# Product-key experts: picking the best pairs' indices with bf16 one-hots and a copy of the indices spread by ScalarE

**Profile.** How to read it: one execution, slowest core, us unless ns; L and a number is a source line. 1 busy time by engine, 2 the same in 40 slices (tenths; PEclk the granted TensorE clock), 3 DMA queues, 4 the chain that set the end, 5 groups by cost and what they waited for, 6 DMA issues and landing times.

```text
span 2288.1 us, 50184 instructions
## 1 busy us (share of the span) xinstructions
PE 1580.4 (69%) x21896; PEld 1072.0 (47%) x21896; DVE 1683.4 (74%) x3733; ACT 547.5 (24%) x787; POOL 217.9 (10%) x138
## 2 busy tenths in 40 slices
PE   1466435656667776767877869766877868778785
PEld 1244224434434544544544536544555746556455
DVE  5664347778886786687677695478889888898986
ACT  1100011222222232332333345313212122121220
POOL 9100011111111111010001011000000000000000
PEclk8576555556655565575565576567978879789797
DMA  4034472222221122021020210300000000000000
GB/s 130 0 69 96 100 132 54 54 54 55 55 51 31 36 54 48 9 55 47 9 48 27 29 48 27 97 1 1 6 1 6 2 5 6 1 6 1 6 6 6
DMA packets 130220, 84.02 MB, mean 37 GB/s; under 512 B 100690, under 2 KB 118100, under 8 KB 125524
## 3 DMA queue, kind: packets, MB, share of 16 engines
q1 hardware_dynamic: 130004, 80.85, 15.7%
HBM read 31.54 MB, written 49.28 MB: 35 GB/s over the span
## 4 chain that ended last, share of the span: by engine, by line
DVE 48%; PE 33%; issue 11%; POOL 2%; SPq 2%; DMA 2%; ACT 1%; DVEq 0%; ACTq 0%; POOLq 0%
DVE mraw L1175 9%; DVE zb L1223 7%; DVE tb L1218 7%; PE pb L954 4%; PE pb L979 3%; DVE r L1360 3%; PE pb L968 3%; PE pb L849 3%; PE pb L761 2%; PE pb L800 2%; PE pb L869 2%; DVE iv L1287 2%; DVE hoty L1356 2%; PE pb L879 2%; POOL cst L544 2%
## 5 line engine op out<-in xcount | busy, mean ns | idle before, releaser
L1175 DVE TENSOR_REDUCE mraw<-pb 128x2 f32<-128x1024 f32 (+3 forms) x304 | 354.1, 1165 | 163.0 <-PE pb L805 119.0
L800 PE MATMUL pb<-kall,qa 48*128 48x512 bf16 (+3 forms) x768 | 163.5, 464 | 245.7 <-DVE mraw L1175 196.3
L615 ACT ACTIVATE et<-pb 128x1024 f32<-128x1024 f32 x224 | 228.5, 1024 | 308.8 <-PE pb L816 307.1
L1218 DVE TENSOR_TENSOR tb<-cst,zb 128x31 f32<-128x31 f32 (+15 forms) x496 | 196.5, 396 | 64.4 <-POOL cst L544 51.8
L1223 DVE TENSOR_TENSOR zb<-zb,tb 128x31 f32<-128x31 f32 (+15 forms) x496 | 196.2, 396 | 13.5
L849 PE MATMUL pb<-et,a_all 128*9 128x128 f32 x3584 | 200.5, 362 | 2.6 <-ACT et L615 1.9
L800 PEld LDWEIGHTS pb<-kall,qa 48*128 48x128 bf16 x768 | 37.8, 109 | 307.6 <-DVE mraw L1175 247.1
L968 PE MATMUL pb<-r,hoty 128*128 128x64 bf16 x3072 | 124.4, 208 | 64.7 <-DVE r L1360 53.3
L816 PE MATMUL pb<-qm,kall 50*128 50x128 bf16 x2304 | 156.6, 278 | 0.7 <-ACT ed L615 0.7
L968 PEld LDWEIGHTS pb<-r,hoty 128*128 128x128 bf16 x3072 | 119.1, 108 | 75.6 <-DVE r L1360 56.2
L979 PE MATMUL pb<-up_s,su 128*128 128x128 f32 x1024 | 133.7, 287 | 0.0
(11 more groups left out here) (185 smaller groups left out, 2409.8 us busy)
## 6 DMA issues: line engine op xcount, KB each, us to landing
ed_d<-ed SPq DMA_DIRECT2D x32, 1024.0 KB, 4.5
cst<-ed_d SPq DMA_DIRECT2D x128, 64.0 KB, 5.0
qs_d<-qkp SPq DMA_DIRECT2D x48, 128.0 KB, 2.2
ks_d<-qkp SPq DMA_DIRECT2D x48, 128.0 KB, 2.3
qa<-qs_d SPq DMA_DIRECT2D x64, 96.0 KB, 2.7
kall<-ks_d SPq DMA_DIRECT2D x8, 672.0 KB, 21.4
xin<-L_attn_hidden_states SPq DMA_DIRECT2D x4, 512.0 KB
out<-xs SPq DMA_DIRECT2D x8, 256.0 KB, 2.2
```

What stands on the lines that cost most here:

```text
L615: nc.scalar.activation(dst, src, ACT.Exp, scale=SCALE).then_inc(s["exp_done"], 1)
L800: last = mm(place, qa[64 * hh:64 * hh + KR, par, bb, g0 + m, :], kall[64 * hh:64 * hh + KR, batch(s_, bb), g0 + m, c0:c0 + w], start=True, ...
L1175: V.reduce_max(mraw[:, bb, :, g0:g0 + count, c0 // 512], pb[0][:, :].rearrange("p (e n) -> p e n", e=2)[:, :, 0:count * w].rearrange("p e ...
L1218: V.tensor_tensor(tb[:, 0:u, 0:w], xb[:, par, j:j + 1, u:].broadcast_to([P, u, w]), zb[:, 0:u, j:j + 1].broadcast_to([P, u, w]), ALU.mult) ...
```

**Starting point.**

| what | value |
|---|---|
| time, median of 3 runs (lowest to highest) | 2304.28 us (2298.74 to 2307.9) |
| profiled execution, its time and span | 2289.93 us, 2288.1 us |
| mean granted TensorE clock in it | 0.686 |
| busy share: TensorE, VectorE, ScalarE, GpSimd | 69%, 74%, 24%, 10% |
| share of the chain that ended last: VectorE, TensorE, ScalarE | 48%, 33%, 1% |
| VectorE L1316, product with the indices, 1024 f32 | 16 times, 1225 ns each |
| VectorE L1317, sum over eight, 1024 f32 to 128 | 16 times, 1220 ns each |
| VectorE's wait for the exponential (L1324 for L676) | 11.4 us in 5 waits |

**Reference program.**

```python
q = hidden_states @ Wq.T
q = q.reshape(b, t, 2, HEADS, RDIM // 2)
q = jnp.transpose(q, (2, 0, 1, 3, 4))
sim = jnp.einsum('pbthn,hkpn->pbthk', q, keys)
sx, ix = jax.lax.top_k(sim[0], TOPK)
sy, iy = jax.lax.top_k(sim[1], TOPK)
all_scores = (sx[..., :, None] + sy[..., None, :]).reshape(b, t, HEADS, TOPK * TOPK)
all_indices = (ix[..., :, None] * NUM_KEYS + iy[..., None, :]).reshape(b, t, HEADS, TOPK * TOPK)
scores, pk = jax.lax.top_k(all_scores, TOPK)
indices = jnp.take_along_axis(all_indices, pk, axis=-1)
down = down_embed[indices]
up = up_embed[indices]
w = jnp.einsum('btd,bthkd->bthk', hidden_states, down)
w = jax.nn.silu(w) * jax.nn.softmax(scores, axis=-1)
experts_states = jnp.einsum('bthk,bthkd->btd', w, up)
mlp = jax.nn.silu(hidden_states @ Wg.T) * (hidden_states @ Wu.T) @ Wd.T
return mlp + experts_states
```

**Change tried.** The positions' parts are stored in bf16. The one-hots and products move from an f32 tile with the candidates innermost to a bf16 tile `picked` with the candidates outermost and the 128 picks contiguous. The sum over eight is three additions (512, 256 and 128 elements). A table `iotap` of 0..7 in that layout is written once by VectorE. The product needs the indices in the same layout, each repeated for its 8 picks; ScalarE writes them (`ivr`), one copy of 1,024 elements for x and one for y, inside its `selection`, ahead of the exponential. VectorE waits for each of them ahead of its product. The order in which ScalarE's functions are called is not changed.

```diff
--- before.py
+++ after.py
@@ -114,7 +114,7 @@
 
             "xa_ld", "xr_ld", "tab_ld",
             "ac_ready", "at_ps", "at_sb", "y_ps", "h2_ready", "var2", "sd2", "h2T_ps", "h2T_sb", "gu_ps", "sg", "act",
-            "mlp_ps", "q_ps", "q_sb", "sim_ps", "sim_red", "sub_ready", "ex_ready",
+            "mlp_ps", "q_ps", "q_sb", "sim_ps", "sim_red", "sub_ready", "ex_ready", "ivf_ready", "ivr_ready",
             "hot_y", "r_ready", "w_ps", "g_ready", "su_ps", "su_sb", "acc_ps", "out_ready", "out_st",
 
             "dve", "passed_dve", "passed_pe", "passed_pool")
@@ -208,7 +208,10 @@
         scs = sb("scs", [P, B * RH, TOPK], at=ffn)
         pos = sb("pos", [P, B * RH, TOPK], U32, at=ffn)
         pab = sb("pab", [P, 2, B * RH * TOPK], U32, at=ffn)
-        pabf = sb("pabf", [P, 2, B * RH * TOPK], at=ffn)
+        pabf = sb("pabf", [P, 2, B * RH * TOPK], BF16, at=ffn)
+        ivr = sb("ivr", [P, 2, TOPK, B * RH * TOPK], BF16, at=ffn)
+        picked = sb("picked", [P, TOPK, B * RH * TOPK], BF16, at=ffn)
+        iotap = sb("iotap", [P, TOPK, B * RH * TOPK], BF16, at=ffn)
         wsub = sb("wsub", [P, B * RH, TOPK], at=ffn)
         wex = sb("wex", [P, B * RH, TOPK], at=ffn)
         wsum = sb("wsum", [P, B * RH], at=ffn)
@@ -237,7 +240,6 @@
         aT = qT[:, 0, :, :]
         hid = cst[:, C_COS:C_COS + INTER * B].rearrange("p (c b n) -> p c b n", c=4, b=B)
         allsc = grid[:, :].rearrange("p (m a c) -> p m a c", a=TOPK, c=TOPK)
-        oh = grid[:, :].rearrange("p (m a) -> p m a", a=TOPK)
 
 
         def block_of(s_):
@@ -672,6 +674,10 @@
                     nc.scalar.activation(qT[:, c, :, :].rearrange("p b n -> p (b n)"), pb[0][:, (c % 2) * 512:(c % 2) * 512 + 512], ACT.Copy).then_inc(s["q_sb"], 1)
 
             def selection(i):
+                a.wait_ge(s["ivf_ready"], i + 1)
+                for q in range(2):
+                    nc.scalar.activation(ivr[:, q, :, :].rearrange("p a (m k) -> p a m k", k=TOPK),
+                                         ivf[:, q].rearrange("p m a -> p a m").unsqueeze(3).broadcast_to([P, TOPK, B * RH, TOPK]), ACT.Copy).then_inc(s["ivr_ready"], 1)
                 a.wait_ge(s["sub_ready"], i + 1)
                 nc.scalar.activation(wex[:, :, :], wsub[:, :, :], ACT.Exp).then_inc(s["ex_ready"], 1)
 
@@ -1294,7 +1300,9 @@
                 svx = sv[:, 0].rearrange("p t h k -> p (t h) k").unsqueeze(3).broadcast_to([P, TH, TOPK, TOPK])
                 svy = sv[:, 1].rearrange("p t h k -> p (t h) k").unsqueeze(2).broadcast_to([P, TH, TOPK, TOPK])
                 lk(V.tensor_tensor(allsc, svx, svy, ALU.add))
-                lk(V.tensor_copy(ivf[:, :, :, :].rearrange("p q t k -> p (q t k)"), iv[:, :, :, :, :].rearrange("p q t h k -> p (q t h k)")))
+                if i:
+                    v.wait_ge(s["ivr_ready"], 2 * i)
+                V.tensor_copy(ivf[:, :, :, :].rearrange("p q t k -> p (q t k)"), iv[:, :, :, :, :].rearrange("p q t h k -> p (q t h k)")).then_inc(s["ivf_ready"], 1)
                 for m in range(TH):
                     V.max(scs[:, m, :], allsc[:, m].rearrange("p a c -> p (a c)")).then_inc(s["dve"], 1)
                 n[0] += TH
@@ -1310,11 +1318,12 @@
                 lk(V.tensor_scalar(pab[:, 1, :], pf, 7, None, ALU.bitwise_and))
                 lk(V.tensor_copy(pabf[:, :, :], pab[:, :, :]))
                 for q in range(2):
-                    lk(V.tensor_tensor(oh, pabf[:, q, :].unsqueeze(2).broadcast_to([P, TH * TOPK, TOPK]),
-                                       cst[:, C_IOTA:C_IOTA + TOPK].unsqueeze(1).broadcast_to([P, TH * TOPK, TOPK]), ALU.is_equal))
-                    o4 = oh.rearrange("p (m k) a -> p m k a", k=TOPK)
-                    lk(V.tensor_tensor(o4, o4, ivf[:, q].unsqueeze(2).broadcast_to([P, TH, TOPK, TOPK]), ALU.mult))
-                    lk(V.reduce_sum(sel[:, q, :], oh, AX.X))
+                    lk(V.tensor_tensor(picked[:, :, :], pabf[:, q:q + 1, :].broadcast_to([P, TOPK, TH * TOPK]), iotap[:, :, :], ALU.is_equal))
+                    v.wait_ge(s["ivr_ready"], 2 * i + q + 1)
+                    lk(V.tensor_tensor(picked[:, :, :], picked[:, :, :], ivr[:, q, :, :], ALU.mult))
+                    lk(V.tensor_tensor(picked[:, 0:4, :], picked[:, 0:4, :], picked[:, 4:8, :], ALU.add))
+                    lk(V.tensor_tensor(picked[:, 0:2, :], picked[:, 0:2, :], picked[:, 2:4, :], ALU.add))
+                    lk(V.tensor_tensor(sel[:, q, :], picked[:, 0, :], picked[:, 1, :], ALU.add))
                     yield
 
                 lk(V.tensor_scalar(lastk[:, :], sel[:, 0, :], NCH - 0.5, float(NKEY - 1), ALU.is_ge, ALU.mult))
@@ -1429,6 +1438,7 @@
                 next(keys_left)
             next_rows(STEPS - 1, 3)
             run(keys_left)
+            lk(V.tensor_copy(iotap[:, :, :], cst[:, C_IOTA:C_IOTA + TOPK].unsqueeze(2).broadcast_to([P, TOPK, B * RH * TOPK])))
             run(selection(0))
             v.wait_ge(s["acur"], 8 * STEPS)
```

**Outcome.** The edit cost 1.4% of the run time.

| | before | after |
|---|---|---|
| median of 6 runs each, us | 2301.51 (2296.29 to 2307.9) | 2332.43 (2331.73 to 2338.41) |
| ratio to before, 95% interval | | 1.0137 (1.0115 to 1.0159) |
| span of the profiled execution, us | 2288.1 | 2330.2 |
| busy, us: VectorE / ScalarE / TensorE | 1683.4 / 547.5 / 1580.4 | 1663.2 / 563.1 / 1599.6 |
| start of block 0's pair scores, us | 1544.5 | 1554.6 |

VectorE has 20.2 us less to do and the kernel is 31 us longer. The two profiled executions differ by 42 us, more than the medians. The last two rows part this: 31.9 us come between the end of block 0 and the end of block 7, where the changed selection runs seven times. Some 10 us come ahead of the first selection, where both kernels run the same code except for one cast of the new table (0.69 us).

What follows compares the result with a forecast made beforehand. VectorE was taken to set the pace around the selection. Losing 4.6 us in each of seven blocks (32 us), gaining 2.5 us in block 0 and paying 0.7 to 1.2 us for the table gave about 30 us: 2334 us, range 2320 to 2350.

Steps and rivals of the forecast that it cites:

- The main cause: Selection in the expert half: VectorE's product waits for ScalarE's spread behind the evictions; 32 us lost over seven blocks.
- The size per block: Last block, evictions' end to the sum over the weights: sum starts at 2231.6 instead of 2227.0, 4.6 us lost.
- The operation times: VectorE's selection, per half: one-hot and product 0.69 us each, additions 0.43, 0.29, 0.29; about 2.5 us replacing 3.75.
- ScalarE's copy: ScalarE's spread of the indices behind the evictions: a copy of 1,024 elements costs about 1.02 us.
- The exponential: ScalarE's exponential in the last block: put back to about 2229.1, yet ready before the sum over the weights at 2231.6.
- The step that failed: block 0: Block 0's selection, where ScalarE is idle: gains 2.5 us.
- The new table's cast: The new table: costs 0.7 to 1.2 us once.
- The other step that failed: the condition for faster: Should ScalarE reach the spreads early, the product never waits and saved work counts fully: 2285 us; faster by over 0.5%: 0.04.

**Why the prediction was right, and where it failed.**

The prediction was 2334 us with a range of 2320 to 2350, 30 us above the kernel before; measured were 2332.43 us, 30.9 us above it and 1.0137 times its time.

**The main cause.** The change makes VectorE's product of one-hot and indices wait for ScalarE's copies of the indices, and these stand, in ScalarE's order, behind sixteen evictions of the expert gates. The evictions end 7.6 us after VectorE has its first one-hot ready in the last block. The changed kernel's product waited 61.8 us in seven blocks, and the kernel before has no such wait. With only these copies moved ahead of the evictions, and every operation, tile and amount of work kept, the stretch from the first to the last block's end fell from 668.6 to 640.1 us, and the median of the whole kernel from 2332.4 to 2311.0 us; in the kernel before they are 636.7 and 2301.5 us.

**The size per block.** I took 4.6 us a block from the last block: the first copy 1.1 us after the last eviction, then 1.8, 2.5 and 0.8 us of VectorE's work up to the sum over the weights. The trace shows 1.05, 1.83, 2.56 and 0.85 us, which makes 6.3 us from the end of the last eviction to that sum, where the kernel before took 1.7: 4.6 us. (My own terms add up to 4.5; the rest is rounding.) At this mark all seven blocks behave alike, 6.30 us in each against 1.73 to 2.10 before. From one block's final scaling to the next they don't: the growth is 3.1 to 7.2 us a block. In all it is 31.9 us, where I had 32. That it comes so close is partly luck, as the evictions ended 1.9 us later in all and the rest of the blocks took 1.5 us less, neither of which I had counted.

**The operation times.** I had estimated 0.69, 0.69, 0.43, 0.29 and 0.29 us for a half from neighbouring rows; they took 692, 692, 425, 292 and 292 ns. The Trainium skill, page "VectorE: DVE Perf Modes", section "What auto-detection actually checks", says that two results a cycle need every tensor in 16 bits at step 1 and that a two-source operation gets no further. The trace agrees: 692 ns for 1,024 bf16 elements against 1,226 ns in f32. The last addition, with 128 bf16 elements in and f32 out, took 292 ns, as the all-f32 operations of 128 do.

**ScalarE's copy.** I had 1.02 us from an eviction of the same size, and it took 1.05 us. That ScalarE reaches it late is its program order. The Trainium skill, page "PSUM — Partial Sum Buffer", section "Engine vs sequencer instructions", says that the queues of ScalarE and VectorE are strictly first in, first out; the timeline agrees, with the indices converted by 2247.5 us, the block's first eviction starting at 2249.3 and its last at 2262.9, and the copy starting only at 2263.4.

**The exponential.** I said that it would be late by two copies and hidden behind VectorE's work. The wait for it, 11.4 us before, is gone after. With the copies added to the kernel before and never read, the same delay shows by itself: the stretch from the first to the last block's end grows by 15.0 us, less than half of the 31.9 us. In the changed kernel the same delay is hidden, as predicted, and adds nothing.

**The step that failed: block 0.** The prediction counted "Block 0, where ScalarE is idle, gains 2.5 us". Its selection did get that much shorter, from 16.4 us (1544.5 to 1560.9) to 13.9 us (1554.6 to 1568.5). But VectorE then waited 6.0 us for the next block's attention output where it had waited 3.5 us, and from the start of block 0's selection to its final scaling it took 103.0 us after and 102.9 us before. The work saved there bought nothing. The new table's cast, for which I gave 0.7 to 1.2 us, took 0.69 us. The error of 2.5 us is small beside 31 us, and smaller than the scatter of the executions.

**The other step that failed: the condition for faster.** I had written that if ScalarE reached its copies early, the saved work would count in full and the time would be 2285 us. That was too simple. With the copies ahead of the evictions the kernel took 2311.04 us, no faster than the 2301.67 us of the kernel before, because the exponential, still behind the evictions, became what VectorE waited for: 32.3 us. With the exponential moved to the middle of the evictions as well it took 2280.88 us, and the kernel before with only its exponential moved there took 2286.61 us. Between these two the saved 17.5 us of work showed as 6.8 us in one trace of each, and 11.0 us went into waits for the attention output that TensorE and ScalarE prepare. The exponential in the middle makes the evictions ahead of that output some 4 us a block longer, so it isn't shown what the saved work is worth without it.

**What to carry to other kernels.**

When work is handed to an engine that looks idle (ScalarE was busy 24% of the span), read where in its program order the new instruction stands and when the engine gets there, not its busy share: here 2.0 us of copies, placed behind a run of evictions, cost 4.6 us a block. Count the cost of a late operand from the moment its engine comes free: the time until it is there (1.05 us here) plus the work that still follows it (5.24 us), less what this stretch took before (1.7 us). And before the saved work of one engine is counted, look for the next thing that it will wait for: here it was the exponential, and with that out of the way the attention output.

**What the runs showed of the hardware.**

I had not expected the switch of ScalarE's table to be this tight. Its load took 1,283 ns each time; in the changed kernel's last block it began at 2265.38, 0.02 us after the copies' end, and the exponential started at 2266.67, 0.01 us after it, so a switch costs about 1.3 us here.

In the middle of a run of evictions it costs more. With the exponential moved there, TensorE stood still for 2.40 us, and in seven of seven blocks of the kernel with bf16 one-hots, and in four of seven of the kernel with f32 ones, its granted clock then went from 1.00 to 0.5, that is from 2.4 to 1.2 GHz, for some 3.5 us. The sixteen evictions, 14.2 us long in the kernel before, took 16.7 us where the clock stayed up and 18.4 us where it fell. So the pause cost about 2.6 us and the lower clock 1.6 us more.

ScalarE's copy repeats each index for its 8 picks and turns the layout round. That costs nothing that shows: 1,047 ns from f32 in SBUF to bf16, against 1,024 ns for an f32 eviction of 1,024 elements from PSUM.
